# The weighted sum of narrow attention heads: P^T moving over V in fp32 32-column tiles, in place of fp16 products with P^T stationary

## The chip, the cores and the metric

One core of a Trainium2 chip runs the whole program in one launch. The metric is device time in microseconds, the median of three runs. TensorE (PE), VectorE (DVE), ScalarE (ACT), GpSimd (POOL) and the DMA-issuing SyncE (SP) each work through their own list of instructions and wait for one another by semaphores.

## The reference

Four layers follow one another on x of 4 batches, 512 tokens, 256 channels. Layers 0, 2 and 3 are "narrow": 16 heads of 16 channels. Layer 1 is wide (16 heads of 64 channels, then eight experts); the change leaves it alone. What matters here, for a narrow layer:

```
mod = silu(c) @ w_ada + b_ada                 # shifts, scales, gates
h = layernorm(x) * (1 + scale) + shift
q, k, v = split(h @ w_qkv)                    # 16 heads of 16
attn = softmax(q k^T * 16**-0.5)              # layer 0: all 512 keys; layer 2: windows of 256; layer 3: causal
o = (attn @ v) @ w_proj + b_proj
x = x + gate * o
x = x + gate2 * (gelu(layernorm'(x) @ w_fc1 + b1) @ w_fc2 + b2)
```

## The kernel before

Everything is fp32 in effect. Scores are bf16 products of Q and K that are each split in three bf16 parts and stacked into 96 rows (KROWS); one pass over 96 rows gives a score of fp32 accuracy. The parts go to memory and back (`regroup`, DMA on SP) to get from channel order into rows per head, in `QS` and `KS`.

A narrow layer's batch is one turn of `body` in five functions, one per engine. It has an attention stretch, and after it output projection, the projections of the next batch, `regroup` for the next batch, and the two fc products. In the attention stretch scores are made twice.

- **First scores** (PE, `first_scores`, L1015): queries on partitions, keys along. Slots of up to 512 columns, NA per head, in the two PSUM banks 0 and 1. DVE takes the negated maximum of each (`maxima`, L857); `a_free` hands the bank back.
- **Turn of the maxima**: DVE splits them in two bf16 parts, L865 and L866; PE transposes them (`turn_maxima`, L1029) for two heads at once, ACT copies them as rows 96 and 97 of `QS` (L732), where KS holds ones. So the second scores come out with the maximum taken off.
- **Second scores** (PE, `second_scores`, L1043): keys on partitions, queries along. Slots of up to 1024 columns, NS per head, in banks 2 to 5, two slots deep. ACT writes exp of them, scaled, into `PT` (L741), which is P^T, in fp32.
- **Weighted sum** (PE, `weigh`, L1064): P is used as its upper 16 bits (`high`, a bf16 view of PT) and a rest in fp16, `PL`, which POOL and DVE work out (`low_parts`, L949). V is split too: `VP` holds 17 columns of high parts (16 channels and a one, which sums the weights) and 17 of rests (L811, L813, in `split_in`). For each tile of 128 queries and 128 keys two products, each with a 128x128 tile of P^T stationary and 34 columns of V moving.
- **Outputs** (DVE, `outputs`, L874 to L880): the two halves are added, the reciprocal of the sum is taken, two products write `ON`. PE transposes `ON` (L1100), and the projection (L1106) follows.

The order is written out by hand. PE's first scores lead by three heads (LEAD), the weighted sum lags by two (LAG), and the three buffers of PT and PL (PB) come free with `pv_done`. DVE's list per head: maxima of half a later head, its share of `low_parts`, the other maxima, and after every second head `outputs`; five steps of the next batch's layer norm (`norm_in`) are put in between. POOL's list is `low_parts` for each head, with `GB` and `XB` after the third and fourth. SP waits for the last `pv_done` of a batch before `regroup` of the next.

Of the kernel before, what the change touches and what calls it, by code (L numbers as in the profile page):

```python
# [27 lines left out]
P = 128  # L28
# [12 lines left out]
KMAX = KROWS + 2  # L41
# [14 lines left out]
def config(name, window, causal, eps, gelu):  # L56

    c = Space()
    c.name, c.causal, c.eps, c.gelu, c.scale, c.dve_links = name, causal, eps, gelu, HD ** -0.5, 78
# [14 lines left out]
    c.b_base = [sum(c.b_width[:s]) for s in range(len(c.b_slots))]  # L74

    c.at = {}
    for s, slot in enumerate(c.b_slots):
        for k, col, q0, n in slot:
            for t in range(q0 // P, (q0 + n) // P):
                c.at[k, t] = c.b_base[s] + col + P * t - q0  # L80

    w = c.b_width
    if window == T:
        c.low_dve, c.low_pool = [(0, 0, T)], [(0, T, w[0]), (1, 0, w[1])]
    else:
        c.low_dve, c.low_pool = [(0, 0, w[0] // 4)], [(0, w[0] // 4, w[0])]
    c.total = narrow_totals(len(c.a_slots), len(c.b_slots), len(c.low_dve), len(c.low_pool))
    c.keys_of = [[k for k in range(TT) if (k, t) in c.at] for t in range(TT)]
# [3 lines left out]
def narrow_totals(na, ns, n_low_dve, n_low_pool):  # L92
# [14 lines left out]
def narrow_semaphores(L, sem):  # L107
# [29 lines left out]
    L.s_neg_parts = sem("n_neg_parts")  # L137
# [99 lines left out]
def build(nc, io, layers=(0, 1, 2, 3)):  # L237
    ctx = ExitStack()
    with ctx:
# [38 lines left out]
        with ExitStack() as s:  # L278
# [4 lines left out]
            n.VF = sb("VF", [P, TT, HEADS, VW], within=s)  # L283

            n.XB = sb("XB", [P, TT, D], within=s)
            n.TMP = sb("TMP", [P, TT, D], within=s)
            n.QS = sb("QS", [KMAX, HEADS, T], BF16, within=s)
            n.KS = sb("KS", [KMAX, HEADS, T], BF16, within=s)
            n.VP = sb("VP", [P, TT, HEADS, 2, VW], F16, within=s)
            n.NEG = sb("NEG", [P, 2, TT], within=s)  # L290
            n.NEGP = sb("NEGP", [P, 2, TT, 2], BF16, within=s)
            n.PT = sb("PT", [P, PB, TT * T], within=s)
            n.PL = sb("PL", [P, PB, TT * T], F16, within=s)
            n.OLO = sb("OLO", [P, 2, TT, VW], within=s)
            n.OSUM = sb("OSUM", [P, 2, TT, VW], within=s)
            n.RS = sb("RS", [P, 2, TT], within=s)
# [4 lines left out]
            n.GT = n.PT[:, 0:2, :].rearrange("p a (b t) -> p (a b) t", t=T)  # L301
            n.cols2 = sb("cols2", [P, 32], within=s)
            n.rows2 = sb("rows2", [P, 5, D], within=s)
# [293 lines left out]
def narrow_sync(sp, g, L, first):  # L597
# [24 lines left out]
    def body(i, last):  # L622
        if not last:

            sp.wait_ge(L.s_pv_done, L.past["pv_done"] + i * HEADS + HEADS)
            regroup(sp, g, L, i + 1)

    batches(sp, body)
    if L.next:
# [3 lines left out]
        sp.wait_ge(L.s_pv_done, L.past["pv_done"] + B * HEADS)  # L633
# [26 lines left out]
def narrow_pool(pool, g, L):  # L660
    n, w = g.n, g.w
    if L.follows:
        pool.sem_inc(L.s_mb, 2)
    else:

        pool.memset(n.KS[KROWS:KMAX, :, :], 1.0).then_inc(L.s_mb, 1)
        pool.wait_ge(L.s_mb, L.past["mb"] + 1)
        pool.memset(n.VF[:, :, :, HD:VW], 1.0).then_inc(L.s_mb, 1)
        pool.wait_ge(L.s_mb, L.past["mb"] + 2)
        split(pool, g, L, 0)  # L670

    def body(i, last):

        for h in range(HEADS):
            if h == 2:

                if last:
                    pool.wait_ge(L.s_resid2, L.past["resid2"] + 2 * (B - 1))
                else:
                    pool.wait_ge(L.s_resid2, L.past["resid2"] + 2 * i)  # L680
                pool.wait_ge(L.s_xb2, L.past["xb2"] + i)
            if h == 3:
                pool.wait_ge(L.s_gbias, L.past["gbias"] + i + 1)
            low_parts(pool, g, L, i, h, L.low_pool, L.s_lo_pool)
            if h == 2:

                pool.wait_ge(L.s_gates_in, L.past["gates_in"] + 16)
                pool.tensor_tensor(n.GB[:, :, :, :], n.G[:, bass.ds(i, 1), :, :],
                                   L.rows[:, ROW_BIAS:ROW_BIAS + 2, :].unsqueeze(1), ALU.mult).then_inc(L.s_gbias, 1)
            if h == 3:  # L690

                pool.tensor_tensor(n.XB[:, :, :], tiles(g.X, i), n.GB[:, :, 0, :].to_broadcast([P, TT, D]), ALU.add)\
                    .then_inc(L.s_xb1, 1)
# [28 lines left out]
def narrow_scalar(act, g, L):  # L722
# [6 lines left out]
    def body(i, last):  # L729
        for p in range(PAIRS):  # L730
# [3 lines left out]
            for h in (2 * p, 2 * p + 1):  # L734
                if h >= PB:
                    act.wait_ge(L.s_pv_done, L.past["pv_done"] + i * HEADS + h - PB + 1)
                for s in range(NS):
                    k = h * NS + s
                    act.wait_ge(L.s_b_full, L.past["b_full"] + i * HEADS * NS + k + 1)
# [52 lines left out]
def split_in(dve, g, L, link, b, stored=True):  # L792
# [17 lines left out]
    for t in range(TT):  # L810
        link(dve.tensor_copy(n.VP[:, t, :, 0, :], n.VF[:, t, :, :]), wait=t == TT - 1)  # L811
# [1241 lines left out]
```

## Time and profile before

| | us |
|---|---|
| median of 3 runs | 3002.16 (3001.72 to 3003.27) |
| profiled execution, its span | 3003.7 |
| PE, DVE, ACT, POOL busy | 2169.7, 1897.4, 915.5, 1002.6 |
| attention stretches of layers 0, 2, 3 (four each) | 415.94, 263.83, 300.40 |

### The profile page before, as it was taken

How to read it: one execution, taken by the hardware profiler on the slowest of the kernel's cores; microseconds unless marked ns; L12 is line 12 of the kernel's file. 1: busy time of each engine (PE TensorE's matmuls, PEld its weight loads, DVE VectorE, ACT ScalarE, POOL GpSimd, SP SyncE). 2: the span in 40 equal slices, each digit the busy share in tenths (PEclk: the TensorE clock that was granted, in tenths of full speed). 3: DMA queues.
4: the chain of work that ended last, by engine and by line, in shares of the span. 5: the costliest groups of instructions: out<-in, count | busy, mean ns of one | idle time of the engine just before them, and what ended most of it. 6: DMA issues, size and time to landing. Idle time of an engine off the chain costs nothing.

```text
span 3003.7 us, 46653 instructions
## 1 busy us (share of the span) xinstructions
PE 2169.7 (72%) x16433; PEld 1366.3 (45%) x16433; DVE 1897.4 (63%) x4245; ACT 915.5 (30%) x1281; POOL 1002.6 (33%) x786
## 2 busy tenths in 40 slices
PE   3677776877587687687687379277877787777876
PEld 2243443434254354354345367154545555454554
DVE  3775758594867867867865442275764747575662
ACT  0332324241333333333334022032322323232331
POOL 2342435152334334334334032233322323342431
PEclk7576676867798898898899589657668587887887
DMA  6104040601000000000000233514135060404220
GB/s 151 29 26 40 1 64 1 109 1 65 22 1 1 9 1 1 9 1 1 8 1 10 78 122 103 94 42 63 30 33 71 3 109 2 64 14 51 36 29 28
DMA packets 74060, 114.60 MB, mean 38 GB/s; under 512 B 5356, under 2 KB 67180, under 8 KB 69752
## 3 DMA queue, kind: packets, MB, share of 16 engines
q1 hardware_dynamic: 70776, 107.56, 19.0%
q0 software_dynamic: 3072, 4.20, 0.7%
q8 instruction: 136, 2.23, 0.3%
q14 instruction: 76, 0.62, 0.1%
HBM read 86.54 MB, written 25.19 MB: 37 GB/s over the span
## 4 chain that ended last, share of the span: by engine, by line
PE 31%; issue 25%; DVE 22%; DMA 8%; POOL 7%; ACT 4%; SPq 3%; DVEq 0%; POOLq 0%; ACTq 0%
DMA KS<-parts 7%; PE PS L1535 4%; POOL PL L949 4%; PE PS L1625 3%; DVE NEG L857 3%; SPq L593 3%; DVE m_NEG L1454 2%; PE PS L1015 2%; PE PS L1947 2%; PE PS L1958 2%; DVE m_QS L1432 2%; POOL QKP L656 2%; PE PS L980 2%; PE PS L1589 2%; PE PS L1043 2%
## 5 line engine op out<-in xcount | busy, mean ns | idle before, releaser
L949 POOL TENSOR_TENSOR PL<-PT 128x512 f16<-128x512 f32 (+2 forms) x320 | 416.7, 1308 | 865.8 <-ACT PT L741 848.8
L857 DVE TENSOR_REDUCE NEG<-PS 128x1 f32<-128x512 f32 (+4 forms) x640 | 369.0, 605 | 206.1 <-PE PS L1015 143.4
L1015 PE MATMUL PS<-KS,QS 96*128 96x512 bf16 (+3 forms) x768 | 315.2, 455 | 238.1 <-DMA KS<-parts 109.6
L741 ACT ACTIVATE PT<-PS 128x1024 f32<-128x1024 f32 (+1 forms) x320 | 285.3, 895 | 405.6 <-PE PS L1043 271.3
L1043 PE MATMUL PS<-QS,KS 98*128 98x512 bf16 (+3 forms) x768 | 272.8, 457 | 57.1 <-ACT QS L732 56.3
L1275 POOL TENSOR_TENSOR m_PL<-m_PT 128x512 f16<-128x512 f32 x192 | 207.5, 1091 | 140.5 <-ACT m_PT L1341 136.1
L1015 PEld LDWEIGHTS PS<-KS,QS 96*128 96x128 bf16 x768 | 81.4, 115 | 347.1 <-DVE NEG L857 169.6
L1589 PE MATMUL PS<-m_KS,m_QS 128*128 128x512 f16 x256 | 122.4, 491 | 160.2 <-DVE m_NEG L1454 129.3
L732 ACT COPY QS<-PS 2x1024 bf16<-2x1024 bf16 x96 | 96.4, 1004 | 414.3 <-PE PS L1029 412.9
L911 DVE TENSOR_TENSOR TMP<-PS,G 128x512 f32<-128x512 f32 x48 | 33.2, 692 | 298.3 <-PE PS L1132 239.9
L1341 ACT ACTIVATE m_PT<-PS 128x512 f32<-128x512 f32 x256 | 150.3, 597 | 224.2 <-PE PS L1610 222.5
L1064 PE MATMUL PS<-VP,PT 128*128 128x34 f16 x2176 | 193.1, 193 | 35.2 <-DVE OSUM L875 24.2
L1064 PEld LDWEIGHTS PS<-VP,PT 128*128 128x128 bf16 x2176 | 166.7, 108 | 94.8 <-issue 47.6
L1535 PE MATMUL PS<-m_wqkv,m_HT 128*128 128x512 f32 x384 | 174.1, 604 | 16.8 <-DVE m_QKN L1419 12.1
L1125 PE MATMUL PS<-OT,w_fc 128*128 128x512 f32 x384 | 173.2, 610 | 13.9 <-ACT OT L752 13.9
L1064 PE MATMUL PS<-VP,PL 128*128 128x34 f16 x2176 | 180.3, 187 | 0.0
L1454 DVE TENSOR_REDUCE m_NEG<-PS 128x1 f32<-128x512 f32 x256 | 165.5, 683 | 16.5 <-PE PS L1589 13.6
L1132 PE MATMUL PS<-w_fc,PT 128*128 128x256 f32 x768 | 169.0, 381 | 9.3 <-ACT PT L758 9.3
L1064 PEld LDWEIGHTS PS<-VP,PL 128*128 128x128 f16 x2176 | 154.2, 109 | 42.7 <-issue 33.7
L949 DVE TENSOR_TENSOR PL<-PT 128x512 f16<-128x512 f32 (+1 forms) x192 | 137.8, 718 | 41.4 <-ACT PT L741 38.7
L1132 PEld LDWEIGHTS PS<-w_fc,PT 128*128 128x128 f32 x768 | 144.9, 190 | 38.5 <-ACT PT L758 19.3
L1625 PEld LDWEIGHTS PS<-m_VP,m_PT 128*128 128x128 bf16 x2048 | 136.3, 99 | 55.6 <-issue 15.5
(228 smaller groups left out, 4345.7 us busy)
## 6 DMA issues: line engine op xcount, KB each, us to landing
parts<-QKP SPq DMA_DIRECT2D x36, 512.0 KB, 2.9
QS<-parts SPq DMA_DIRECT2D x72, 256.0 KB, 12.6
KS<-parts SPq DMA_DIRECT2D x72, 256.0 KB, 17.2
e_W<-in_w_fc1e SPq DMA_DIRECT2D x8, 1024.0 KB, 4.8
e_W<-in_w_fc2e SPq DMA_DIRECT2D x8, 1024.0 KB, 6.9
w_fc<-in_fc SPq DMA_DIRECT2D x6, 1024.0 KB, 13.4
w_ada<-in_ada SPq DMA_DIRECT2D x3, 1536.0 KB, 7.8
G<-gates SPq DMA_DIRECT2D x3, 1024.0 KB, 4.7
```

The costliest lines, as they stand in the source:

```text
L741: act.activation(n.PT[:, h % PB, b0:b0 + wd], PS[:, bank:bank + 2, :].rearrange("p a b -> p (a b)")[:, 0:wd], ACT.Exp, scale=L.scale).then ...
L857: dve.tensor_reduce(n.NEG[:, j, t0:t0 + nt], PS[:, k % 2, 0:nt * keys].rearrange("p (a b) -> p a b", b=keys), AX.X, ALU.max, negate=True). ...
L949: eng.tensor_tensor(n.PL[:, h % PB, c0:c1], n.PT[:, h % PB, c0:c1], high(n.PT, h)[:, c0:c1], ALU.subtract)\
L1015: mm = pe.matmul(PS[:, k % 2, col:col + nk], n.QS[0:KROWS, h, t * P:(t + 1) * P], n.KS[0:KROWS, h, k0:k0 + nk], start=True, stop=not L.causal)
L1043: mm = pe.matmul(out, n.KS[:, h, kt * P:(kt + 1) * P], n.QS[:, h, q0:q0 + nq], start=True, stop=not L.causal)
L1064: mm = pe.matmul(PS[:, 6, c0:c0 + 2 * VW], weights[:, a:a + P], n.VP[:, k, h, :, :].rearrange("p s d -> p (s d)"), start=k == ks[0] and pa ...
L1132: mm = pe.matmul(PS[:, 6 + t // 2, (t % 2) * D:(t % 2 + 1) * D], n.GT[:, c, t * P:(t + 1) * P], w.fc2[:, c, :], start=c == 0, stop=c == HC ...
L1275: eng.tensor_tensor(n.PL[:, h % PB, b0:b0 + wd], n.PT[:, h % PB, b0:b0 + wd], high(n.PT, h)[:, b0:b0 + wd], ALU.subtract).then_inc(s_ready, 1)
L1454: dve.tensor_reduce(m.NEG[:, h % 2, s:s + 1], PS[:, s % 2, :], AX.X, ALU.max, negate=True)\
L1535: mm = pe.matmul(PS[:, 3 * (t % 2) + a, :], m.HT[:, c, t * P:(t + 1) * P], m.wqkv[:, c, c0:c0 + WHC], start=c == 0, stop=c == C2 - 1)
L1589: pe.matmul(PS[:, s % 2, :], m.QS1[:, h, s * P:(s + 1) * P], m.KS1[:, h, :], start=True, stop=True).then_inc(L.s_a_full, 1)
L1625: mm = pe.matmul(PS[:, 6, t * WVW:(t + 1) * WVW], weights[:, a:a + P], m.VP[:, v, s, h, :], start=s + part + v == 0, stop=(s, part, v) == ...
```

## The change

The weighted sum is transposed. V is stationary, 32 columns of it for each head (17 used, the rest belongs to its neighbour and is not read later), and P^T moves, both in fp32. Four heads make a group; head m of a group writes PSUM partitions 32m to 32m+31 of bank 6. P and V are not split any more, so `PL`, `VP`, `low_parts` and their semaphores go. The sum of a group comes out as channels by queries; ACT copies it to `U`, PE transposes it in fp32 into bank 7 (`turn_sums`), and DVE takes one reciprocal and one product per group.

The negated maxima become one bf16 row (KMAX is 97), written by the reduction itself, with two buffers; since the row is taken off every score of a query and the sum of the weights is taken from the same exponents, its rounding cancels.

The order is new. A unit u is a group and one of its NS slots; PT has a ring of three units. Each unit has two halves: second scores of two heads, then four first-score slots of the next group, then half of the weighted sum of the unit before. Turns of maxima and sums are put in between. DVE writes its residual products straight into X, without `TMP`. `GB` and `XB` stand at the head of POOL's list. SP's `regroup` waits for the last `b_full` in place of `pv_done`. The memset of ones now fills all of VF.

```diff
-KMAX = KROWS + 2
+KMAX = KROWS + 1
+GROUP = 4
+GROUPS = HEADS // GROUP
+RING = 3
+VCOLS = 32
...
+            n.NEG = sb("NEG", [P, 2, 2, TT], BF16, within=s)
+            n.PT = sb("PT", [P, RING, GROUP, 2 * T], within=s)
+            n.U = sb("U", [P, T], within=s)
+            n.RS = sb("RS", [P, TT, GROUP], within=s)
...
-            sp.wait_ge(L.s_pv_done, L.past["pv_done"] + i * HEADS + HEADS)
+            sp.wait_ge(L.s_b_full, L.past["b_full"] + i * L.total_b + L.total_b)
...
-            low_parts(pool, g, L, i, h, L.low_pool, L.s_lo_pool)
...
+        def exponents(u, m):
+            s, k = u % NS, u * GROUP + m
+            act.wait_ge(L.s_b_full, L.past["b_full"] + i * L.total_b + k + 1)
+            if u >= RING:
+                act.wait_ge(L.s_pv_unit, L.past["pv_unit"] + i * GROUPS * NS + u - RING + 1)
+            bank, wd = 2 + 2 * (k % 2), L.b_width[s]
+            act.activation(n.PT[:, u % RING, m, 0:wd],
+                           PS[:, bank:bank + 2, :].rearrange("p a b -> p (a b)")[:, 0:wd],
+                           ACT.Exp, scale=L.scale).then_inc(L.s_b_free, 1)
+
+        def sums_out(q):
+            act.wait_ge(L.s_pv_unit, L.past["pv_unit"] + i * GROUPS * NS + (q + 1) * NS)
+            if q > 0:
+                act.wait_ge(L.s_u_turned, L.past["u_turned"] + i * GROUPS + q)
+            act.copy(n.U[:, :], PS[:, 6, :]).then_inc(L.s_u_out, 1)
+
+        maxima_rows(0)
+        for u in range(GROUPS * NS):
+            q, s = u // NS, u % NS
+            for half in (0, 1):
+                exponents(u, 2 * half)
+                exponents(u, 2 * half + 1)
+                if s == 0 and half == 0:
+                    maxima_rows(2 * q + 1)
+                if s == NS - 1 and half == 1 and q + 1 < GROUPS:
+                    maxima_rows(2 * q + 2)
+                if s == 0 and half == 1 and q > 0:
+                    sums_out(q - 1)
+        sums_out(GROUPS - 1)
...
-    for t in range(TT):
-        link(dve.tensor_copy(n.VP[:, t, :, 0, :], n.VF[:, t, :, :]), wait=t == TT - 1)
-    for t in range(TT):
-        dve.tensor_tensor(n.VP[:, t, :, 1, :], n.VF[:, t, :, :], n.VP[:, t, :, 0, :],
-                          ALU.subtract).then_inc(L.s_v_ready, 1)
...
-                link(dve.tensor_copy(n.NEGP[:, :, :, 0], n.NEG[:, :, :]))
-                dve.tensor_tensor(n.NEGP[:, :, :, 1], n.NEG[:, :, :], n.NEGP[:, :, :, 0], ALU.subtract)\
-                    .then_inc(L.s_neg_parts, 1)
...
+        def outputs(q):
+
+            dve.wait_ge(L.s_u_turned, L.past["u_turned"] + i * GROUPS + q + 1)
+            o = PS[:, 7, :].rearrange("p (t m d) -> p t m d", m=GROUP, d=VCOLS)
+            link(dve.reciprocal(n.RS[:, :, :], o[:, :, :, HD]))
+            dve.tensor_tensor(
+                n.ON[:, :, GROUP * HD * q:GROUP * HD * (q + 1)].rearrange("p t (m d) -> p t m d", d=HD),
+                o[:, :, :, 0:HD], n.RS[:, :, :].unsqueeze(3).to_broadcast([P, TT, GROUP, HD]), ALU.mult)\
+                .then_inc(L.s_on, 1)
+
+        for h in range(GROUP):
+            maxima(h, range(NA))
...
+def next_maxima(NA, NS, q, s, half):
+
+    per = GROUP * NA // (2 * NS)
+    first = (2 * s + half) * per
+    return [(GROUP * (q + 1) + k // NA, k % NA) for k in range(first, first + per)]
...
+        def turn_sums(q, maxima_before):
+            pe.wait_ge(L.s_u_out, L.past["u_out"] + i * GROUPS + q + 1)
+            pe.wait_ge(L.s_neg_rows, L.past["neg_rows"] + i * PAIRS + maxima_before)
+            if q > 0:
+                pe.wait_ge(L.s_on, L.past["on"] + i * GROUPS + q)
+            for t in range(TT):
+                mm = pe.transpose(PS[:, 7, t * P:(t + 1) * P], n.U[:, t * P:(t + 1) * P], g.ident[:, :])
+            mm.then_inc(L.s_u_turned, 1)
...
+        def weigh(u, half):
+
+            q, s = u // NS, u % NS
...
+            if half == 0:
+                pe.wait_ge(L.s_b_free, L.past["b_free"] + i * L.total_b + u * GROUP + GROUP)
+                if s == 0 and q > 0:
+                    pe.wait_ge(L.s_u_out, L.past["u_out"] + i * GROUPS + q)
+            part = L.b_slots[s]
+            part = part[:len(part) // 2] if half == 0 else part[len(part) // 2:]
+            for kt, col, q0, nq in part:
+                for m in range(GROUP):
+                    v0 = (kt * HEADS + GROUP * q + m) * VW
+                    mm = pe.matmul(PS[VCOLS * m:VCOLS * (m + 1), 6, q0:q0 + nq], n.VF[:, v0:v0 + VCOLS],
+                                   n.PT[:, u % RING, m, col:col + nq],
+                                   start=kt in L.first_keys, stop=kt in L.last_keys)
+            if half == 1:
+                mm.then_inc(L.s_pv_unit, 1)
...
+        for h in range(3):
+            first_scores(h, range(NA))
+        turn_maxima(0, 0)
+        first_scores(3, range(NA))
+        sums = 0
+        for u in range(GROUPS * NS + 2):
+            q, s = u // NS, u % NS
+            for half in (0, 1):
+                if u < GROUPS * NS:
+                    second_scores(u, 2 * half)
+                    second_scores(u, 2 * half + 1)
+                    if s == 0 and half == 0:
+                        turn_maxima(2 * q + 1, sums)
+                if q + 1 < GROUPS:
+                    for h, slot in next_maxima(NA, NS, q, s, half):
+                        first_scores(h, [slot])
+                    if s == NS - 1 and half == 1:
+                        turn_maxima(2 * q + 2, sums)
+                if 0 < u <= GROUPS * NS:
+                    weigh(u - 1, half)
+                if half == 0 and u >= NS + 1 and (u - 1) % NS == 0:
+                    turn_sums(sums, min(PAIRS, 2 * q + 2))
+                    sums += 1
```

## Rows read from the trace of the kernel before

**Rows 1.** The page: busy time of each engine.
```profile
PE 2169.7 (72%) x16433; PEld 1366.3 (45%) x16433; DVE 1897.4 (63%) x4245; ACT 915.5 (30%) x1281; POOL 1002.6 (33%) x786
```

**Rows 2.** Windows, layer 0: length, busy us per engine, granted clock, DMA.
```profile
254.75:360.26 105.51, 78.55 (x704) 38.07 (x704) 90.34 (x162) 40.78 (x40) 52.81 (x34) 0.56 0.00 1
...
sum 415.94, PE 306.81 PEld 149.14 DVE 354.76 ACT 164.41 POOL 210.42; mean PE 76.70 PEld 37.28 DVE 88.69 ACT 41.10 POOL 52.61
```

**Rows 3.** Windows of layer 2: one stretch and the sum of four.
```profile
2076.17:2141.79 65.62, 46.87 (x448) 30.76 (x449) 52.87 (x130) 25.69 (x25) 27.64 (x18) 0.50 0.00 0
...
sum 263.83, PE 187.78 PEld 123.46 DVE 213.18 ACT 102.76 POOL 110.73; mean PE 46.94 PEld 30.87 DVE 53.30 ACT 25.69 POOL 27.68
```

**Rows 4.** Windows of layer 3: sum of four; L857, then L741, in one.
```profile
sum 300.40, PE 227.56 PEld 151.56 DVE 238.46 ACT 122.27 POOL 137.58; mean PE 56.89 PEld 37.89 DVE 59.62 ACT 30.57 POOL 34.40
...
2600.37:2675.85 75.48, 29.02 (x64) 0.77 0.01 2
...
2600.37:2675.85 75.48, 22.19 (x32) 0.77 0.01 2
```

**Rows 5.** Windows between two stretches of layer 0; the VP casts there.
```profile
193.44:254.75 61.31, 48.56 (x169) 32.23 (x169) 26.34 (x56) 13.70 (x18) 12.38 (x9) 0.89 0.59 78
...
219.03 5.01 DVE L811 CAST VP<-VF 128x272 f16<-128x272 f32 x4
```

**Rows 6.** Instructions by line, second stretch of layer 0.
```profile
L857 DVE TENSOR_REDUCE NEG<-PS 128x1 f32<-128x512 f32 x64 | 42.1, 685 | 16.4 <-PE PS L1015 14.8 <-DVE ST L532 0.2 <-DVE NW L544 0.2
...
L741 ACT ACTIVATE PT<-PS 128x1024 f32<-128x1024 f32 x32 | 32.7, 1023 | 51.2 <-PE PS L1043 51.1
...
L1064 PEld LDWEIGHTS PS<-VP,PT 128*128 128x128 bf16 x256 | 19.1, 109 | 9.8 <-issue 6.8 <-POOL PL L949 2.5
...
L949 DVE TENSOR_TENSOR PL<-PT 128x512 f16<-128x512 f32 x16 | 12.9, 804 | 3.0 <-ACT PT L741 3.0
...
L865 DVE CAST NEGP<-NEG 128x8 bf16<-128x8 f32 x8 | 11.6, 1449 | 0.3
...
L880 DVE TENSOR_TENSOR ON<-OSUM,RS 128x64 f32<-128x64 f32 x16 | 11.4, 754 | 0.3
...
L732 ACT COPY QS<-PS 2x1024 bf16<-2x1024 bf16 x8 | 8.0, 1004 | 29.7 <-PE PS L1029 29.5
```

**Rows 7.** PE's timeline, first stretch: start, length, instructions.
```profile
86.51 1.03 PE L1015 MATMUL PS<-KS,QS 96*128 96x512 bf16 x2 [38.02 <-DMA KS<-parts]
...
92.08 1.21 PE L1015 MATMUL PS<-KS,QS 96*128 96x512 bf16 x2 [0.19 <-DVE NEG L857]
...
93.22 1.01 PE L1029 MATMUL PS<-identb,NEGP 128*2 128x128 bf16 x8
...
95.95 1.06 PE L1043 MATMUL PS<-QS,KS 98*128 98x512 bf16 x2
...
96.81 1.06 PE L1015 MATMUL PS<-KS,QS 96*128 96x512 bf16 x2
...
110.08 0.23 PE L1064 MATMUL PS<-VP,PT 128*128 128x34 f16 x1
...
110.55 0.19 PE L1064 MATMUL PS<-VP,PL 128*128 128x34 f16 x1
```

**Rows 8.** Timeline at the full clock: scores, then fp32 fc1 and fc2.
```profile
128.86 0.39 PE L1015 MATMUL PS<-KS,QS 96*128 96x512 bf16 x1 [1.79 <-DVE NEG L857]
...
129.08 0.63 PE L1043 MATMUL PS<-QS,KS 98*128 98x512 bf16 x2
...
216.98 13.99 PE L1125 MATMUL PS<-OT,w_fc 128*128 128x512 f32 x32 [1.18 <-ACT OT L752]
...
231.75 14.08 PE L1132 MATMUL PS<-w_fc,PT 128*128 128x256 f32 x64 [0.78 <-ACT PT L758]
```

**Rows 9.** Windows of the wide layer 1.
```profile
800.00:1000.00 200.00, 153.39 (x1495) 92.07 (x1494) 142.67 (x318) 75.21 (x130) 73.84 (x66) 0.92 0.01 1
```

**Rows 10.** Timeline: the transposes that end the first stretch.
```profile
193.44 1.97 PE L1100 MATMUL PS<-ident,ON 128*128 128x128 f32 x8 [1.36 <-DVE ON L880]
```

More of the change, by code:

```diff
@@ L846, in body, with maxima @@
             dve.wait_ge(L.s_resid2, L.past["resid2"] + 2)
-        def maxima(h, slots=range(NA)):
+        def maxima(h, slots):
             p, j = h // 2, h % 2
-            if j == 0 and p > 0 and 0 in slots:
-                dve.wait_ge(L.s_neg_parts, L.past["neg_parts"] + i * PAIRS + p)
+            if j == 0 and p > 1 and 0 in slots:
+                dve.wait_ge(L.s_neg_rows_psum, L.past["neg_rows_psum"] + i * PAIRS + p - 1)
             for s in slots:
@@ L883, in body @@
-        for h in range(LEAD):
-            maxima(h)
-        for h in range(HEADS):
-            split = NA // 2 if NS > 1 else NA
-            if h + LEAD < HEADS:
-                maxima(h + LEAD, range(split))
-            low_parts(dve, g, L, i, h, L.low_dve, L.s_lo_dve)
-            if h + LEAD < HEADS:
-                maxima(h + LEAD, range(split, NA))
-            if h % 2 == 1 and h > LAG:
-                outputs((h - LAG) // 2)
-            if 4 <= h < 9 and not last:
-                norm_in(dve, g, L, link, i + 1, [h - 4])
-            elif 4 <= h < 9 and L.next:
-                norm_in(dve, g, L.next, link, 0, [h - 4])
@@ new lines, in body @@
+        for h in range(GROUP):
+            maxima(h, range(NA))
+        stage = 0
+        for u in range(GROUPS * NS + 2):
[3 more added lines that the diff above has]
+                    for h, slot in next_maxima(NA, NS, q, s, half):
+                        maxima(h, [slot])
+                if half == 0 and u >= NS + 1 and (u - 1) % NS == 0:
+                    outputs((u - 1) // NS - 1)
+                if u >= GROUPS * NS // 2 and stage < 5:
+                    if not last:
+                        norm_in(dve, g, L, link, i + 1, [stage])
+                    elif L.next:
+                        norm_in(dve, g, L.next, link, 0, [stage])
+                    stage += 1
@@ new lines, in second_scores @@
+        def second_scores(u, m):
+            q, s = u // NS, u % NS
+            h, k = GROUP * q + m, u * GROUP + m
+            if m % 2 == 0 and s == 0:
+                pe.wait_ge(L.s_neg_rows, L.past["neg_rows"] + i * PAIRS + h // 2 + 1)
+            if k >= 2:
+                pe.wait_ge(L.s_b_free, L.past["b_free"] + i * L.total_b + k - 1)
+            bank = 2 + 2 * (k % 2)
+            for kt, col, q0, nq in L.b_slots[s]:
+                out = PS[:, bank + col // 512, col % 512:col % 512 + nq]
+                mm = pe.matmul(out, n.KS[:, h, kt * P:(kt + 1) * P], n.QS[:, h, q0:q0 + nq],
+                               start=True, stop=not L.causal)
+                if L.causal:
+                    mm = pe.matmul(out[:, 0:P], g.identb[:, :], g.maskkq[:, :], start=False, stop=True)
+            mm.then_inc(L.s_b_full, 1)
@@ new lines, in weigh @@
+        def weigh(u, half):
+            q, s = u // NS, u % NS
+            if u == 0 and half == 0 and last and L.next:
+                pe.wait_ge(L.next.s_ms, L.next.past["ms"] + 1)
+            if half == 0:
[12 more added lines that the diff above has]
+                mm.then_inc(L.s_pv_unit, 1)
```

207 lines of the change are left out of this document (51 added, 156 removed).

## The prediction

> **What bounds the kernel now.** I read the page first: no engine is busy above 72% of the span [rows 1], so what a change is worth must be read stage by stage. The windows then show that the three narrow layers spend 415.9, 263.8 and 300.4 us in the twelve stretches from the first score product to the transposes of the result [rows 2 to 4]: 104.0, 66.0 and 75.1 us a batch, 980 us together. Only these stretches hold what the change touches on a path. The stretch between two of them takes some 61 us with DMA at 0.59 [rows 5]; the Q and K parts go through memory there, and the change leaves that route alone.
>
> Inside a stretch of layer 0 the groups of instructions tell who is slow. DVE is busy 90.3 of 105.5 us, PE 78.6 at a granted clock of 0.56, ACT 40.8, POOL 52.8 [rows 2]. DVE's 90 us are 64 maxima of 0.685 (42.1), the 16 subtractions for PL (12.9), a cast of eight elements that takes 1.45 us on average (11.6), the ON products (11.4), and small things [rows 6]. Per head that is 5.6 us of DVE in a period of 6.6. In layer 2 the clock stays at 0.50, that is 1.2 GHz, in all four stretches [rows 3].
>
> **The change, part by part.** Removed from each batch: POOL's and DVE's subtractions into PL (POOL's 52.8 us, DVE's 12.9 in layer 0), the hi/lo split of the maxima (L865 and L866), the steps that make VP, and most of `outputs`, five DVE steps per head pair before and two per four heads after. VP is made between the stretches, 5.0 us for its four casts, while the DMA brings the next Q and K [rows 5]; I count it at nothing, and if it were not covered it would be those 5 us a batch. DVE in layer 0 falls to 64 x 0.685 = 43.8 plus about 9 for norm stages and the new outputs: some 53 us. DVE is no longer the bound. The earlier start of `regroup` (wait on b_full) buys nothing, since its first wait, for qk_hi of the next batch, comes later.
>
> Moved: the order on PE. A half unit is now two second scores, then four first-score tiles in a row, then the products with V. First scores have two PSUM banks, so a tile needs the maximum two before it. With 0.22 us a 512-column product at the full clock [rows 8], 0.17 from its last column to its end (0.39 less 0.22), and 0.685 a maximum: tiles 1 and 2 go at once, tile 3 waits for maximum 1 (0.22 + 0.2 + 0.69 = 1.1), tile 4 for maximum 2 (1.85), and it ends at 2.08. PE is thus held 2.08 us where it streams 0.88. This wait stands in the place of those removed; what is queued behind it on PE is the V product.
>
> Added: per half unit of layer 0 four fp32 products of 512 columns, each with 32 stationary columns, in four different column strips. fp32 streams at 0.43 us per 512 columns at full clock and 0.22 per 256 [rows 8]. No row shows products in different strips. Bounds: in line, 4 x 0.43 = 1.72; all at once, 0.43. The old product cost almost nothing, 16 in 0.49 us [rows 7], so the change gives PE more to do at either bound. I take the strips as independent, each product starting when its own load is in, with the loads in line at the 0.11 us of the nearest load row [rows 6]: 0.43 + 3 x 0.11 = 0.76. The Trainium skill, "TensorE: Matmul & The Clock Gate", Part 3, says that products in distinct column groups run concurrently and gives 2.38x for three; no run here shows it, and it would put the four at about 0.6.
>
> Layer 0, one batch. Before the first second scores: 12 tiles at the pace of 0.695 (the first and the fifth pair start 5.57 apart, [rows 7]), a turn of the maxima 0.95, four more tiles 2.7: 12.0 (9.4 now, 95.95 less 86.51). Unit 0 at the low clock (0.43 a product, [rows 7]): two halves of 4 x 0.43 + 2.5 + half a turn = 9.4. Units 1 to 5, ten halves at the full clock of 4 x 0.22 + 2.08 + 0.76 + 0.37 (turns of maxima and sums) = 4.09, and at two group boundaries 0.6 for the 1.0 us row copy on ACT [rows 6], of which the V product hides 0.76: 42.1. Units 6 and 7 have no first scores and go at ACT's pace: 8 x 1.023 [rows 6] + one row copy + the copy of U, an estimate of 0.6 from the 1024-column row, + 0.7 of waits = 10.5. The tail: two last halves 1.5, U copy 0.6, four fp32 transposes 1.0 (half of the eight at L1100, [rows 10]), reciprocal and product 0.6, waits 0.5: 4.2. Sum 78.2; gain 25.8.
>
> Layer 2, with the same steps: 6 x 0.695 + 0.95 + copy and waits 1.4 = 6.6; unit 0 10.9; units 1 and 2 each 9.9 (eight V products of 256 columns per half, paced by loads, 8 x 0.11 + 0.22 = 1.1, and a turn in every half); unit 3 6.4; tail 4.9. Sum 48.6; gain 17.4.
>
> Layer 3: a head's four maxima take 29.02/16 = 1.81 and its exponents 22.19/16 = 1.39 [rows 4]. Start 3 x 1.81 + 0.95 + 1.8 = 8.2; first group 14; two groups of 13.0 (scores 3.0, first tiles 4 x 1.3, V products 2.4, turns 1.5, waits 0.9); last group 8.3; tail 3.7. Sum 60.2; gain 14.9.
>
> Four batches each: 4 x 58.1 = 232 us at the full clock. The clock will not hold everywhere. The nearest row is the wide layer, whose scores, maxima and V products have the same shape: 0.92 granted over 200 us [rows 9], so about 16% of it at the low level. A half unit costs about 2.0 us more there (1.3 in layer 3); with 14, 6 and 12 halves, 4 x (4.5 + 1.9 + 2.5) = 36 us go back. Net gain 197. The profiled span is 3003.7, 1.5 above the median of the runs shown, so 3003.7 - 197 - 1.5 = 2805 us.
>
> **Rivals.**
>
> *In line.* The four strips take turns, 0.43 each. That adds 11.5, 4.2 and 4.5 us a batch, 81 in all, and gives back the 36, because a PE without gaps keeps its clock as in the fully busy fc stages [rows 8]: 2850 us. For it: no fp32 product in this trace overlaps another; against it: nothing in the code orders the strips.
>
> *Layer 2 stays at 1.2 GHz*, as all through [rows 3]. Its halves then cost 2.0 more: about 12 a batch, 48 in all: 2853. For it: overlapped V products leave PE with idle time; against it: the halves are denser in columns than now.
>
> *The switch drains.* Each V half sits between 128-column products. If PE empties at every switch, the lead-out of 0.17 is paid twice in each of 160 halves (16 + 8 + 16 per batch of the three layers, four batches): 54 us, 2859. The Trainium skill, "TensorEngine Tiling (Array Packing)", Key Properties, says that changing the tiling mode drains TensorE. Against a large price: the old turn of the maxima, two columns wide, also sits between 128-wide scores, and eight of it take only 1.01 us at the low clock, 0.86 of it streaming [rows 7].
>
> *Closer to DVE's pace.* If the first tiles do not stop PE (DVE runs ahead, the row copies hide), layers 0, 2 and 3 need about 61 (DVE's 53 and the tail), 42 and 50 us (ACT's exponents and row copies with start and tail): up to 368 us, 2636; midway from there to the forecast is 2720. Against it: two banks, and the pace of 0.695 in the prologue.
>
> *Slower.* fp32 with a 32-column tile needs twice the passes, 0.86 per 512 columns, in line. Over *in line* that is 64 x 0.43, 64 x 0.22 and 17.1 us a batch, 234 in all: 3084. It turns slower from 0.71 us per 512-column product on. Against it: 0.43 holds in every full-clock fp32 row here, whatever the stage [rows 8].
>
> **How the numbers follow.** Chances: forecast 0.47, in line 0.18, layer 2 low 0.11, draining 0.09, DVE's pace 0.10, slower 0.05. The likeliest gives 2805. The low end takes in DVE's pace, 2705; the high end the three dearer ones with some of two together, 2895. A measurement of this kernel tells about 0.2% (6 us) from no change; faster by more than that 0.94, within 0.02, slower 0.04.
>
> **What the profile after would show.** A stretch near 78, 49 and 60 us; no POOL work in it but GB and XB; DVE near 53 of 78 in layer 0; PE's idle time before first scores ended by the maxima; granted clock 0.8 or more after the first unit. Four V products that start 0.1 apart prove overlap, 0.43 apart *in line*. If layer 2 still shows 0.50, its term falls. The prediction is wrong above all if a V product costs more than 0.43, or if PE is held less than 2 us by the first tiles.

## The result, and the profile after

The changed kernel takes 2791.8 us (median of four runs, 2787.8 to 2797.1); the kernel before took 3002.7 beside it. The ratio is 0.930, interval 0.929 to 0.931. The forecast was 2805, its range 2705 to 2895. The profiled execution went from 3003.7 to 2795.3 us, 208.4 less, and the rows below are of it.

The page after, busy time per engine (before: [rows 1]):

```profile
PE 2092.1 (75%) x13809; PEld 1199.0 (43%) x13809; DVE 1459.5 (52%) x3381; ACT 925.4 (33%) x1329; POOL 586.7 (21%) x466
```

Windows of the attention stretches after: the second of layer 0, then the sums of four for layers 0, 2 and 3, and the stretch between the first two (columns as in [rows 2]):

```profile
226.09:309.67 83.58, 69.39 (x336) 20.42 (x337) 48.01 (x98) 41.11 (x44) 0.00 (x0) 0.82 0.00 0
...
sum 335.14, PE 279.04 PEld 81.93 DVE 187.33 ACT 165.68 POOL 3.60; mean PE 69.76 PEld 20.48 DVE 46.83 ACT 41.42 POOL 0.90
...
sum 219.86, PE 178.44 PEld 93.17 DVE 113.06 ACT 108.21 POOL 3.60; mean PE 44.61 PEld 23.29 DVE 28.27 ACT 27.05 POOL 0.90
...
sum 259.17, PE 216.56 PEld 104.75 DVE 141.83 ACT 124.85 POOL 3.65; mean PE 54.14 PEld 26.19 DVE 35.46 ACT 31.21 POOL 0.91
...
169.94:226.09 56.15, 45.23 (x169) 29.76 (x169) 19.30 (x48) 13.71 (x18) 15.85 (x11) 0.96 0.64 84
```

Against [rows 2 to 4] the stretches give 80.8 + 44.0 + 41.2 = 166.0 us. The other 42.4 of the 208.4 came from outside them, where the forecast had nothing, 36.6 of it from the nine stretches that lie between two of one layer: 56.15 against 61.31 us in the row that answers to [rows 5].

PE is now busy longest in a stretch. Groups of instructions by line, the same second stretch (to be read against [rows 6]):

```profile
L850 DVE TENSOR_REDUCE NEG<-PS 128x1 bf16<-128x512 f32 x64 | 40.5, 688 | 26.6 <-PE PS L990 25.4
L719 ACT ACTIVATE PT<-PS 128x1024 f32<-128x1024 f32 x32 | 31.0, 1023 | 22.5 <-PE PS L1029 22.5
L990 PE MATMUL PS<-KS,QS 96*128 96x512 bf16 x64 | 28.9, 492 | 16.6 <-DVE NEG L850 9.7 <-DMA KS<-parts 6.9
L1029 PE MATMUL PS<-QS,KS 97*128 97x512 bf16 x64 | 20.2, 444 | 2.3 <-ACT QS L710 2.2
L1049 PE MATMUL PS<-PT,VF 128*32 128x512 f32 x128 | 18.4, 632 | 0.6 <-ACT PT L719 0.6
```

A maximum and an exponent take what they took (0.69 and 1.02 us), but DVE waits 25.4 us for PE and PE 9.7 us for DVE.

PE's timeline in the first stretch: unit 1 at the low clock, two halves at the full clock, the start of one group of V products by itself, and two rows between the first and the second stretch:

```profile
111.38 1.94 PE L1049 MATMUL PS<-PT,VF 128*32 128x512 f32 x8
113.25 1.89 PE L1029 MATMUL PS<-QS,KS 97*128 97x512 bf16 x4
...
122.32 0.39 PE L990 MATMUL PS<-KS,QS 96*128 96x512 bf16 x1 [0.21 <-DVE NEG L850]
122.64 1.07 PE L1049 MATMUL PS<-PT,VF 128*32 128x512 f32 x8
123.64 1.04 PE L1029 MATMUL PS<-QS,KS 97*128 97x512 bf16 x4
124.52 0.60 PE L990 MATMUL PS<-KS,QS 96*128 96x512 bf16 x2
125.68 0.39 PE L990 MATMUL PS<-KS,QS 96*128 96x512 bf16 x1 [0.57 <-DVE NEG L850]
126.28 0.39 PE L990 MATMUL PS<-KS,QS 96*128 96x512 bf16 x1 [0.21 <-DVE NEG L850]
126.60 1.06 PE L1049 MATMUL PS<-PT,VF 128*32 128x512 f32 x8
127.60 0.60 PE L1029 MATMUL PS<-QS,KS 97*128 97x512 bf16 x2
...
122.64 0.63 PE L1049 MATMUL PS<-PT,VF 128*32 128x512 f32 x3
...
171.97 3.72 PE L1094 MATMUL PS<-w_proj,OT 128*128 128x256 f32 x16 [0.94 <-DVE OT L883]
...
226.09 1.03 PE L990 MATMUL PS<-KS,QS 96*128 96x512 bf16 x2 [6.93 <-DMA KS<-parts]
```

One half runs from 123.64 to 127.60: 0.88 for the second scores, 2.08 for the four first tiles (124.52 to 126.60, with the two waits for maxima that were forecast), 1.00 for the V products. The loop issues four V products there (one key tile, four heads), and the row says x8: **an fp32 product is two records**. The row with x3 covers a window of 20 ns: three records have begun in it, by the loop's order in three strips.

### The profile page after: what moved, and what is told of

It reads as the page before. It is cut to its first block and busy times, and to the rows that moved or that the text cites. A ratio compares the mean times of both kernels' runs of the same rounds, so it can differ in the third digit from the quotient of the medians.

```text
span 2795.3 us, 39086 instructions
## 1 busy us (share of the span) xinstructions
PE 2092.1 (75%) x13809; PEld 1199.0 (43%) x13809; DVE 1459.5 (52%) x3381; ACT 925.4 (33%) x1329; POOL 586.7 (21%) x466
## 5 line engine op out<-in xcount | busy, mean ns | idle before, releaser
L850 DVE TENSOR_REDUCE NEG<-PS 128x1 bf16<-128x512 f32 (+4 forms) x640 | 360.2, 608 | 333.5 <-PE PS L990 242.7
L719 ACT ACTIVATE PT<-PS 128x1024 f32<-128x1024 f32 (+2 forms) x320 | 270.0, 895 | 203.5 <-PE PS L1029 134.3
L710 ACT COPY QS<-PS 1x1024 bf16<-1x1024 bf16 x96 | 96.5, 1005 | 419.3 <-PE PS L1006 418.1
L639 POOL TENSOR_TENSOR QKF<-QKF,QKP 128x512 f32<-128x512 f32 x48 | 59.0, 1253 | 838.3 <-DVE QKP L798 838.3
L1029 PE MATMUL PS<-QS,KS 97*128 97x512 bf16 (+3 forms) x768 | 191.8, 373 | 29.0 <-ACT QS L710 26.3
L1049 PE MATMUL PS<-PT,VF 128*32 128x512 f32 (+3 forms) x1536 | 169.3, 513 | 6.9 <-ACT U L727 4.4
L1613 PE MATMUL PS<-m_VP,m_PT 128*128 128x65 f16 x2048 | 145.9, 196 | 11.9 <-DVE m_ON L1457 11.0
L1613 PE MATMUL PS<-m_VP,m_PL 128*128 128x65 f16 x2048 | 145.1, 196 | 0.0
L1029 PEld LDWEIGHTS PS<-QS,KS 97*128 97x128 bf16 x768 | 80.1, 111 | 147.2 <-issue 90.0
L1613 PEld LDWEIGHTS PS<-m_VP,m_PL 128*128 128x128 f16 x2048 | 128.9, 99 | 0.0
## 6 DMA issues: line engine op xcount, KB each, us to landing
QS<-parts SPq DMA_DIRECT2D x72, 256.0 KB, 12.2
```

Of the source, the lines that this page charges most:

```text
L719: act.activation(n.PT[:, u % RING, m, 0:wd], PS[:, bank:bank + 2, :].rearrange("p a b -> p (a b)")[:, 0:wd], ACT.Exp, scale=L.scale).then_ ...
L850: dve.tensor_reduce(n.NEG[:, p % 2, j, t0:t0 + nt], PS[:, k % 2, 0:nt * keys].rearrange("p (a b) -> p a b", b=keys), AX.X, ALU.max, negate ...
L1029: mm = pe.matmul(out, n.KS[:, h, kt * P:(kt + 1) * P], n.QS[:, h, q0:q0 + nq], start=True, stop=not L.causal)
L1049: mm = pe.matmul(PS[VCOLS * m:VCOLS * (m + 1), 6, q0:q0 + nq], n.VF[:, v0:v0 + VCOLS], n.PT[:, u % RING, m, col:col + nq], start=kt in L.f ...
L1613: mm = pe.matmul(PS[:, 6, t * WVW:(t + 1) * WVW], weights[:, a:a + P], m.VP[:, v, s, h, :], start=s + part + v == 0, stop=(s, part, v) == ...
```

## The experiments

**One strip for all four heads.** The four products of a key tile all write partitions 0 to 31, so the sums of four heads run together.

```diff
-                    mm = pe.matmul(PS[VCOLS * m:VCOLS * (m + 1), 6, q0:q0 + nq], n.VF[:, v0:v0 + VCOLS],
+                    mm = pe.matmul(PS[0:VCOLS, 6, q0:q0 + nq], n.VF[:, v0:v0 + VCOLS],
...
-                                   start=kt in L.first_keys, stop=kt in L.last_keys)
+                                   start=kt in L.first_keys and m == 0,
+                                   stop=kt in L.last_keys and m == GROUP - 1)
```

> The changed kernel with the products of all four heads of a group written to one column strip (PSUM partitions 0 to 31) in place of four strips; the sums of the four heads run together and are not the reference's. Theory A (the strips run at once, and an fp32 product is two passes of 0.43 us per 512 columns, so four in line take 3.44 us in place of 1.0): +39, +19 and +23 us a batch in layers 0, 2 and 3, some of it hidden behind exponents or won back by the clock: about 3090 us, slower than the kernel before. Rival (the strips give nothing, the four take 1.0 us because a 32-column product is cheap): 2792, unchanged.

3080.5 us, ratio 1.026 (1.023 to 1.030), near the 3090 of theory A: slower than before. PE's timeline of this kernel, one V half and the scores behind it:

```profile
132.69 3.62 PE L1049 MATMUL PS<-PT,VF 128*32 128x512 f32 x8
136.24 1.04 PE L1029 MATMUL PS<-QS,KS 97*128 97x512 bf16 x4
```

The half holds PE 3.55 us in place of 1.00. That the strips overlap decides the sign of the whole change.

**A half is two heads with all their keys.** The same products, but two strips with two products each in a half.

```diff
-            part = L.b_slots[s]
-            part = part[:len(part) // 2] if half == 0 else part[len(part) // 2:]
-            for kt, col, q0, nq in part:
-                for m in range(GROUP):
+            for m in (2 * half, 2 * half + 1):
+                for kt, col, q0, nq in L.b_slots[s]:
```

> The changed kernel with each half of the weighted sum holding two heads with all keys of the slot, head by head, in place of four heads with half of the keys. Consecutive products then share a strip. Theory A1 (each strip works off its own products, so two strips run side by side: 1.72 us a half in place of 1.0): about +29 us over one batch of each layer, 2890. Theory A2 (products start strictly in order, so only the last of one head meets the first of the next: 2.6 to 3.0 us a half): about 2990. Rival (strips give nothing): 2792.

2870.5 us, ratio 0.957 (0.955 to 0.959), as theory A1 had it. PE's timeline, one V half and what follows:

```profile
123.47 1.92 PE L1047 MATMUL PS<-PT,VF 128*32 128x512 f32 x8
125.33 1.04 PE L1029 MATMUL PS<-QS,KS 97*128 97x512 bf16 x4
```

1.86 us. The three times fit one line: with 0.86 for a product, 1.00 = 1 x 0.86 + 0.14, 1.86 = 2 x 0.86 + 0.14, 3.55 = 4 x 0.86 + 0.11. A strip works off its own products in line, the strips go side by side, and about 0.14 per half is left behind the V products for switching back to 128-column tiles. On the way in some 0.10 is spent before them: in the changed kernel's timeline the last first tile, which streams 0.22, begins at 122.32 and the V products only at 122.64.

**V products between the second and the third first tile.** PE waits there for a maximum.

```diff
-                    for h, slot in next_maxima(NA, NS, q, s, half):
-                        first_scores(h, [slot])
...
+                ahead = next_maxima(NA, NS, q, s, half) if q + 1 < GROUPS else []
+                for h, slot in ahead[:2]:
+                    first_scores(h, [slot])
                 if 0 < u <= GROUPS * NS:
                     weigh(u - 1, half)
+                for h, slot in ahead[2:]:
+                    first_scores(h, [slot])
...
```

The turn of the maxima that stood behind the fourth first tile still does, and so comes after the V products.

> The changed kernel with half of the weighted sum put between the second and the third of the four first-score tiles, in place of after the fourth. Theory A (the first tiles hold PE for 2.08 us because two PSUM banks wait for DVE's maxima, and the V products stand in the queue behind that wait): the 1.0 us of V products fills the wait, a half of layer 0 falls from 3.96 to about 3.0 us; 9, 5 and 6 us a batch: about 2715. Rival (DVE or ACT sets the pace of a half, PE only shows its slack there): 2780 to 2800.

2749.7 us (2730.0 to 2754.2), ratio 0.917 (0.916 to 0.919): faster than both kernels, between theory A (2715) and the rival (2780 to 2800). Its profiled execution is the fastest of its five (2730.0, its span 2728.2), so its windows show more gain than the median. PE's timeline, then the windows' sum for layer 0:

```profile
116.71 0.60 PE L990 MATMUL PS<-KS,QS 96*128 96x512 bf16 x2
117.24 1.06 PE L1049 MATMUL PS<-PT,VF 128*32 128x512 f32 x8
118.23 0.63 PE L990 MATMUL PS<-KS,QS 96*128 96x512 bf16 x2
118.70 1.03 PE L1029 MATMUL PS<-QS,KS 97*128 97x512 bf16 x4
119.57 0.83 PE L990 MATMUL PS<-KS,QS 96*128 96x512 bf16 x2
120.33 1.06 PE L1049 MATMUL PS<-PT,VF 128*32 128x512 f32 x8
```

```profile
sum 294.71, PE 251.49 PEld 79.74 DVE 187.72 ACT 165.88 POOL 3.60; mean PE 62.87 PEld 19.94 DVE 46.93 ACT 41.47 POOL 0.90
```

A half now takes 3.09 us (117.24 to 120.33) in place of 3.96. Two tiles take 0.76 us from 119.57 where two without a wait take 0.53 from 116.71, so some 0.2 us of waiting is left in it. Layers 0, 2 and 3 give 10.1, 3.6 and 0.9 us a batch; 9, 5 and 6 were expected. The wait for two banks was real. In layer 3 it was half filled, and another grew: over the four stretches PE's wait for the maxima fell from 20.0 to 10.2 us, while its wait for ACT's copy of the maxima into `QS` rose from 12.2 to 22.5.

**Second scores of the second head moved behind the third first tile**, on top of the last version.

```diff
                     second_scores(u, 2 * half)
-                    second_scores(u, 2 * half + 1)
+                    late = q + 1 < GROUPS and (s, half) != (0, 0)
+                    if not late:
+                        second_scores(u, 2 * half + 1)
...
+                if u < GROUPS * NS and late:
+                    second_scores(u, 2 * half + 1)
...
```

> The version with the V products between the second and third first tile, and besides the second scores of the half's second head moved behind the third first tile, in all halves that have first tiles but the first of a group. If PE still stands idle before the fourth tile for the maximum of the second, up to 0.44 us of streaming go into that gap: 9, 3 and some 12 halves a batch in layers 0, 2 and 3, 4, 1.3 and up to 4 us a batch, 2715 to 2735 us. Rival: the exponents of the moved scores then start later and the next half waits for its banks instead: 2745 to 2770 us.

2767.6 us, ratio 0.922 (0.921 to 0.924): 18 us worse than without it, in the range of the rival. Only some 0.2 us of idle time was left to fill in a half, as the timeline above shows. The windows' sum for layer 0:

```profile
sum 312.02, PE 262.13 PEld 79.46 DVE 189.46 ACT 167.86 POOL 3.60; mean PE 65.53 PEld 19.87 DVE 47.36 ACT 41.96 POOL 0.90
```

Of the 17.3 us by which this is longer than the last sum (the two profiled executions lie 37 us apart, the medians 18), PE is busy for 10.6, at a granted clock of 0.84 to 0.88 against 0.88 to 0.90, and idle for 6.7. So both the clock and waits are in the loss; that the rival's wait for banks is among them isn't shown.

**The kernel before, without the rests of P.** `low_parts` and its products are left out; P is rounded to its upper 16 bits. Nothing else of the change is in it.

```diff
-            low_parts(pool, g, L, i, h, L.low_pool, L.s_lo_pool)
...
-            low_parts(dve, g, L, i, h, L.low_dve, L.s_lo_dve)
...
-                for part, weights in enumerate((high(n.PT, h), n.PL[:, h % PB, :])):
+                for part, weights in enumerate((high(n.PT, h),)):
...
```

> The kernel before with the rests of P left out: no subtraction on POOL or DVE, and only the products with the upper 16 bits of P, so the sums are of less accuracy; V still split, old order. Theory B (the split of P, its load on DVE and POOL, was what the change took off the path): about 2840. Theory C (the new order and the transposed product bring the gain, the split lay beside it): 2960 to 3000.

2773.9 us, ratio 0.925 (0.922 to 0.928), 66 us below theory B. The removal of the split of P alone, in the old order, gives more than the whole change. What the change adds is that nothing is rounded away, at 18 us more.

**The rests of P worked out, but not read.** As the last one, with both `low_parts` kept; in place of the products, the exponents that would overwrite `PT` wait for them.

> The kernel before, with POOL and DVE still subtracting the rests of P, but no product that reads them; the products with the upper 16 bits wait for the exponents alone, so the sums are of less accuracy as in e_nolow. Theory D (what e_nolow won is DVE's and POOL's time): 2940 to 3000, near the kernel before. Theory E (it is the chain exponents, rests, product, and the products themselves): 2770 to 2830, near e_nolow.

2996.8 us, ratio 0.998 (0.997 to 1.000). The products with PL, and waiting for it, cost some 4 us (3000.6 for the kernel before beside it). The price is in the engines that make it, as theory D had it.

**Only POOL, or only DVE, works out its share.** From the last kernel `low_parts` of the other engine is taken out (`c.low_dve = []` or `c.low_pool = []`), with its waits.

> The kernel before with the rests of P not read, as in the run in which both engines still subtract, but only POOL subtracts; DVE's share of the rests of P is left out (the output is that of P rounded to its upper half). Theory P (POOL's work slows DVE's small steps, which sit between the maxima): 2930 to 2990 us, layer 0's four stretches above 380 us, and the eight-element cast still takes over 1.2 us each in layer 0. Theory D (the price is DVE's own subtractions and the wait for an exponent in its list): 2775 to 2830 us, stretches near 300 to 330.

> The mirror of the run in which only POOL subtracts: DVE subtracts its share, POOL does not (the output is that of P rounded to its upper half). Theory P: 2790 to 2850 us, the eight-element cast under 0.5 us each. Theory D: 2930 to 2990 us. If both lie near 2880, the two prices add up.

Only POOL: 2965.2 us, ratio 0.989 (0.988 to 0.991). Only DVE: 2842.0, ratio 0.948 (0.946 to 0.949). DVE's groups of instructions in the second stretch of layer 0 (105.3 us long with POOL alone, 82.4 with DVE alone); with POOL alone:

```profile
L861 DVE TENSOR_REDUCE NEG<-PS 128x1 f32<-128x512 f32 x64 | 42.1, 686 | 20.2 <-PE PS L1018 17.9 <-DVE ST L533 0.2 <-DVE NW L545 0.2
L884 DVE TENSOR_TENSOR ON<-OSUM,RS 128x64 f32<-128x64 f32 x16 | 13.1, 856 | 0.3
L869 DVE CAST NEGP<-NEG 128x8 bf16<-128x8 f32 x8 | 12.6, 1573 | 0.3
L870 DVE TENSOR_TENSOR NEGP<-NEG,NEGP 128x8 bf16<-128x8 f32 x8 | 4.0, 494 | 0.3
L879 DVE TENSOR_TENSOR OSUM<-PS,OLO 128x136 f32<-128x136 f32 x8 | 2.4, 299 | 0.3
```

with DVE alone:

```profile
L860 DVE TENSOR_REDUCE NEG<-PS 128x1 f32<-128x512 f32 x64 | 41.8, 685 | 12.4 <-PE PS L1018 10.9 <-DVE ST L533 0.2
...
L883 DVE TENSOR_TENSOR ON<-OSUM,RS 128x64 f32<-128x64 f32 x16 | 2.9, 221 | 0.3
L878 DVE TENSOR_TENSOR OSUM<-PS,OLO 128x136 f32<-128x136 f32 x8 | 2.4, 299 | 0.3
...
L868 DVE CAST NEGP<-NEG 128x8 bf16<-128x8 f32 x8 | 1.4, 173 | 0.3
L869 DVE TENSOR_TENSOR NEGP<-NEG,NEGP 128x8 bf16<-128x8 f32 x8 | 1.4, 171 | 0.3
```

The same cast of eight elements takes 1573 ns while POOL subtracts and 173 while it doesn't; the ON product 856 and 221. Maxima and sums that read PSUM don't change (686 and 685, 299 and 299). The three slowed groups are 29.7 us with POOL at work and 5.7 without. The fair measure is the kernel without either share, where this stretch is 76.0 us and these groups are 5.7 as well: POOL's share makes it 29.3 longer, 24.0 of it in these groups, and DVE's share, 11.0 us of subtractions on DVE, makes it 6.4 longer. So in layer 0 most of what the split of P loaded onto DVE was POOL's doing. In layer 3 the two kernels' stretches are alike (278.0 and 278.8 for four): there POOL's share costs no more than DVE's.

The Trainium skill, "SBUF — State Buffer", section "SBUF: two separate sides", says that GpSimd and VectorE share one port pair as an exclusive lock, which VectorE needs in a two-port mode or with two SBUF inputs, and that the loser blocks. The rows agree for three of these groups: the ON product and the NEGP subtraction have two SBUF inputs and are slowed, OSUM's sum has one and the maxima none, and they aren't. The cast has one SBUF input and is slowed most; no row tells in which mode it runs, so its reason stays open.

**V's casts put back.** Four casts and four subtractions of VP on DVE, between the stretches, into a free part of PT; nothing reads them.

```diff
...
+    for t in range(TT):
+        link(dve.tensor_copy(vp[:, t, :, 0, :], vf[:, t, :, :]), wait=t == TT - 1)
+    for t in range(TT):
+        link(dve.tensor_tensor(vp[:, t, :, 1, :], vf[:, t, :, :], vp[:, t, :, 0, :], ALU.subtract), wait=False)
```

> The changed kernel with the making of VP put back after the Q and K parts, four casts and four subtractions on DVE, into a part of PT that is free then; nothing reads it. Theory G (the 5 us a batch won between the stretches come from TensorE's clock, which is at 2.4 GHz in the output projection after the new stretch and at 1.2 after the old one, and from the start of the loop's next turn): unchanged, 2785 to 2800. Rival (the 5 us are those of the VP casts): about 5 us more in each of eleven stretches, 2845.

2785.8 us, ratio 0.928 (0.925 to 0.932), an interval that holds the changed kernel's 0.930. The first gap is 56.5 us. The casts cost nothing, and their removal isn't what shortened the gaps.

**P and V in bf16, one pass.** The upper 16 bits of both are read in place (they are rounded to that).

```diff
+def upper(x):
+    return x.bitcast(BF16).rearrange("p (n two) -> p n two", two=2)[:, :, 1]
...
-                    mm = pe.matmul(PS[VCOLS * m:VCOLS * (m + 1), 6, q0:q0 + nq], n.VF[:, v0:v0 + VCOLS],
-                                   n.PT[:, u % RING, m, col:col + nq],
+                    mm = pe.matmul(PS[VCOLS * m:VCOLS * (m + 1), 6, q0:q0 + nq], upper(n.VF[:, v0:v0 + VCOLS]),
+                                   upper(n.PT[:, u % RING, m, col:col + nq]),
```

> The changed kernel with the upper 16 bits of P and of V in its products, bf16, one pass, in place of fp32; the lower bits of both are left out of the weighted sum. Theory A (an fp32 product is two records of 0.43 us, the four strips together 1.0 us a half unit): V products fall to about 0.25 a half; 10, 6 and 6 us a batch: about 2705. Rival (strips hide the passes, the first tiles set the pace): 2770 or more.

2820.1 us (2804 to 2842), ratio 0.939 (0.933 to 0.945): PE streams a quarter as long for a product (one record of 0.22 us at the full clock in place of two of 0.43), and the kernel is slower than the changed one. Windows of layer 0, the second stretch and the sum:

```profile
228.20:320.98 92.78, 80.67 (x273) 24.56 (x273) 48.76 (x98) 41.27 (x44) 0.00 (x0) 0.54 0.00 0
...
sum 352.37, PE 293.98 PEld 91.51 DVE 189.06 ACT 166.02 POOL 3.60; mean PE 73.49 PEld 22.88 DVE 47.26 ACT 41.51 POOL 0.90
```

The granted clock of these stretches fell to 0.54 to 0.65 (the changed kernel: 0.80 to 0.83), and at the lower level every score product takes double: the records of first and second scores are 0.61 and 0.63 us on average in this stretch, and were 0.49 and 0.44 in the changed kernel. The time lies in the rival's range, but neither theory had the clock. The same edit on the version with the spread V products:

> Both edits, the V products between the first tiles and bf16 upper halves (the lower bits of P and V are left out of the weighted sum). If the wait of the first tiles on DVE already hides the products in e_spread, bf16 adds little to it: 2690 to 2730. If the products' own time still counts there, the two gains add: 2640.

2789.4 us, ratio 0.926 (0.920 to 0.932), again slower than without bf16 (2749.7), where both expectations were faster, with the clock in layer 0 at 0.67 to 0.81 where that has 0.88 to 0.90. To part the clock from the products themselves:

**The bf16 products, each issued four times.**

```diff
-                for m in range(GROUP):
+                for again, m in [(a, m) for a in range(4) for m in range(GROUP)]:
...
-                                   start=kt in L.first_keys, stop=kt in L.last_keys)
+                                   start=kt in L.first_keys and again == 0, stop=kt in L.last_keys and again == 3)
```

> The changed kernel with the upper halves of P and V in bf16, each product issued four times and summed (the ratio of the sums is that of one product of rounded P and V). PE then streams as many columns per product as the fp32 one does. If the bf16 version was slower only because a less busy PE is granted 1.2 GHz for longer: 2770 to 2805 us, granted clock of layer 0's stretches back at 0.80 or more. If something else in the bf16 products costs (their operands read with a stride, their loads): above 2830 us with the clock at 0.8, or the clock stays under 0.7.

2793.9 us (2787 to 2798), ratio 0.932 (0.930 to 0.934). Four times the products, and 26 us faster than one. Windows of layer 0, the second stretch and the sum:

```profile
221.75:306.45 84.70, 71.42 (x464) 24.16 (x465) 48.08 (x98) 41.15 (x44) 0.00 (x0) 0.80 0.00 0
...
sum 332.58, PE 277.23 PEld 94.66 DVE 187.04 ACT 165.80 POOL 3.74; mean PE 69.31 PEld 23.66 DVE 46.76 ACT 41.45 POOL 0.94
```

The clock is back at 0.80 to 0.90 and the time at the fp32 kernel's. So the loss came with the clock, and the strided bf16 operands show no cost of their own.

## Why the prediction was right, step by step

The time came within 13 us, but two misses of opposite sign are in it: with the low clock taken in, the stretches were forecast 197 us shorter and were 166 shorter, and the gaps gave 42 that the forecast didn't have. That they nearly cancel is luck. By the prediction's own first sign of being wrong, a V product above 0.43 us, its price of that product was wrong; that four of them start together took most of it back.

- **DVE no longer the bound**: right. It is busy 48.0 us of 83.6 in layer 0 (forecast 53 of 78). The reason for its load was read only by half: the rows of small steps [rows 6] looked like DVE's own price, and the 1449 ns of the cast came mostly from POOL's work.
- **PE held 2.08 us by the first tiles**: right, 124.52 to 126.60, and the version that fills this wait with the V products is 42 us faster. To the hundredth it is chance: the fourth tile begins after 1.76 (forecast 1.85), and 0.32 in place of 0.22 pass until the V products begin.
- **V products, 0.76 a half**: 1.00. The step "fp32 streams at 0.43 us per 512 columns" failed: it divided the fc rows [rows 8] by their count, which counts records, and a product has two (fc1 issues 16 products, and its row says x32). So a product is 0.86, the price of the rival *slower*. The other half of the step, loads in line at 0.11, failed the other way: three strips begin within 20 ns. The 1.00 is 0.86 of streaming and 0.14 of the switch back, where the 0.76 was 0.43 and 0.33 of loads. In line at 0.86 the change would have lost, as the one-strip run did (3080; the rival said 3084). The Trainium skill, "FP8 and Floating Point Precision", "TensorE Precision Notes", says that true fp32 takes four passes through the array. The trace agrees: two records of 0.43 are four times the 0.22 of 512 bf16 columns [rows 8].
- **In line**: no, the strips go side by side. **The switch drains**: in part. The forecast had nothing for the switches; they take 0.10 before the V products and 0.14 behind them, 0.24 in a half where the rival had 0.34. Whether PE empties in that time or loads weights, no run parts.
- **Layer 0**: start 11.45 (12.0), unit 0 9.3 (9.4), units 1 to 5 47.6 (42.1), units 6 and 7 11.0 (10.5), tail 4.2 (4.2). The miss is in units 1 to 5: ten times 0.24 for the V products, and some 3 us in unit 1, which begins at the low clock (V products of 1.9 us, at 111.38); the allowance of 4.5 a batch covers the second.
- **Layers 2 and 3**: 55.0 and 64.8 a batch, forecast with the allowance 50.5 and 62.7. Layer 2's clock rose from 0.50 to 0.68 to 0.73 only, half of the way to the 0.92 that was counted on [rows 9]: the rival *layer 2 low* was half right, and with 4 x 4.5 us this is the largest miss within the stretches. That it is the clock's fits the kernel with V's casts put back: its four stretches of layer 2 ran at 0.73 to 0.81 and took 54.5 us at 0.73 and 51.9 at 0.81.
- **VP at nothing**: right, shown by putting it back. **`regroup` earlier, nothing**: not tried alone.
- **Gaps at nothing**: wrong, 5.2 us in the row of 56.15, in two parts. Before, the last stretch left PE at the low clock: the transposes took 1.97 us [rows 10] and the projection 6.17 (after: 1.09, and 3.72 at 171.97), 3.3 us together. The kernel with P and V in bf16 shows that this part is the clock's: behind its layer 2 stretches, at 0.50 to 0.59, the way from the transposes to the first fc product takes 23.4 to 24.1 us. The kernel before takes the same there, the changed kernel 20.4 to 22.1. And PE stood 8.91 us before its first score, put down to "issue", now 6.93, put down to the DMA of KS: the other 2.0 us. In the kernel that works out the rests of P but doesn't read them it is 6.74, the DMA's too. Before, four of these waits are put down to "issue", in that kernel none: leaving out the products with PL (449 products a stretch, 704 before) is enough. That the shorter PE program starts sooner when the loop turns fits this, but wasn't tried by itself. PE's rows before, then after:

```profile
196.19 6.17 PE L1106 MATMUL PS<-w_proj,OT 128*128 128x256 f32 x16 [0.78 <-DVE OT L902]
...
254.75 1.03 PE L1015 MATMUL PS<-KS,QS 96*128 96x512 bf16 x2 [8.91 <-issue]
...
169.94 1.09 PE L1088 MATMUL PS<-ident,ON 128*128 128x128 f32 x8 [0.81 <-DVE ON L859]
```

Where the gain lies: the split of P cost 226 us (2999.5, the kernel before in that run, less 2773.9), nearly all of it on the engines that made PL, and in layer 0 mainly through POOL. Doing without it exactly, in fp32, needs 1.00 us of PE per half for the V products, and that is bearable only because four strips run side by side.

## What to carry to other kernels

Before counting a GpSimd step as "off the path", compare the time of VectorE's smallest steps while it runs with the same steps elsewhere. Count the products in the code beside the records in a row before a price per product is taken from it. Where the clock falls when PE has less to do, cheaper products can cost time, here even after PE's waits had been filled (2789.4 us against 2749.7): move work into the waits, and read the granted clock again after every product that was made cheaper.

## What the runs showed of the hardware

- Four fp32 products of 32 stationary and 512 moving columns in four column strips take 1.00 us, in two strips 1.86, and in one strip 3.55.
- GpSimd subtracting from SBUF made VectorE's eight-element cast nine times as long (1573 against 173 ns), and left its reads of PSUM alone.
- V products in bf16, a quarter of the streaming, lowered the granted clock of layer 0 from some 0.82 to some 0.6 and cost 28 us; each issued four times, they brought both back.
